# Order of work in the selective scan: softplus tail two sequences behind, B and C projected in slot 1, four state buffers

## What was changed

In the first block `absolute` is issued for sequence b-2 in place of b, with the last two behind the loop. In the second block the state buffers `hs` become four, and the wait of `scan` on `hc_done` and that of `weight` on `summed` are gone. The projection of B and C moves from slot 6 to slot 1, `high_part` from slot 7 to 1, `rest_part` from slot 8 to 3, `low_parts` from slot 8 to 7, and the two waits that guard `ps_m` are set to match.

```diff
                     for b in range(SEQS):
                         if b + 2 < SEQS:
                             norm(b + 2)
-                        absolute(b)
+                        if b >= 2:
+                            absolute(b - 2)
+                    absolute(SEQS - 2)
+                    absolute(SEQS - 1)
...
-            hs = [isb(f"hs{i}", [P, NS, SEQ]) for i in range(2)]
+            hs = [isb(f"hs{i}", [P, NS, SEQ]) for i in range(4)]
...
                     def project_bc(b):
                         need(pe, rest_ready, b)
-                        need(pe, x_added, b - 1)
+                        need(pe, x_added, b - 2)
...
                     def out_proj(b):
                         pe.wait_ge(gated, G * b + G)
-                        need(pe, rest_ready, min(b + 2, SEQS))
+                        need(pe, rest_ready, min(b + 3, SEQS))
...
-                        if at == 6 and b + 1 < SEQS:
+                        if at == 1 and b + 1 < SEQS:
                             project_bc(b + 1)
...
-                        if k % PER == 7 and k // PER + 1 < SEQS:
+                        if k % PER == 1 and k // PER + 1 < SEQS:
                             high_part(k // PER + 1)
...
                     def scan(k):
                         dve.wait_ge(dA_ready, k + 1)
                         dve.wait_ge(dBu_done, k + 1)
-                        need(dve, hc_done, k - 1)
-                        nc.vector.tensor_tensor_scan(hs[k % 2][:, :, :].rearrange("p j l -> p (j l)"), ps_dA[k % 2][:, :],
+                        nc.vector.tensor_tensor_scan(hs[k % 4][:, :, :].rearrange("p j l -> p (j l)"), ps_dA[k % 2][:, :],
...
                     def weight(k):
                         dve.wait_ge(c_made, k + 1)
                         dve.wait_ge(scan_done, k + 1)
-                        need(dve, summed, k + 1 - RING)
                         nc.vector.tensor_tensor(hc[k % RING][:, :, :].rearrange("p j l -> p (j l)"), ps_C[k % 2][:, :],
-                                                hs[k % 2][:, :, :].rearrange("p j l -> p (j l)"), ALU.mult).then_inc(hc_done, 1)
+                                                hs[k % 4][:, :, :].rearrange("p j l -> p (j l)"), ALU.mult).then_inc(hc_done, 1)
...
-                        if at == 8 and b + 1 < SEQS:
+                        if at == 3 and b + 1 < SEQS:
                             rest_part(b + 1)
...
-                        if at == 8 and b + 1 < SEQS:
+                        if at == 7 and b + 1 < SEQS:
                             low_parts(b + 1)
```

## The computation

```python
# x: (16, 256, 128), H = 8 heads, N = 16 states, K = 4 taps, R = 8, Di = 32
xz = einsum('hbld,hed->hble', heads(layernorm(x)), in_proj_w)
u, z = xz[..., :Di], xz[..., Di:]
uc = silu(conv_b + sum over k of shifted(u, k) * conv_w[:, :, k])
dt, Bm, Cm = split(einsum('hbld,hed->hble', uc, x_proj_w), R, N, N)
delta = softplus(einsum('hblr,hdr->hbld', dt, dt_proj_w) + dt_proj_b)
A = -exp(A_log)
# for every step l of the sequence:
h = exp(delta * A) * h + (delta * uc) * Bm
y = sum over n of h * Cm
out = einsum('hblo', (y + uc * D) * silu(z), out_proj_w)
x = x + out
```

## Where the time went without the edit

| what | value |
|---|---|
| median of 3 runs | 5016.1 us (5014.97 to 5018.5) |
| profiled execution: time, span | 5018.44 us, 5016.5 us |
| mean granted TensorE clock | 0.95 |
| busy: PE, DVE, ACT, POOL | 4480.6, 3639.1, 3302.5, 3573.0 us |
| first scan to last scan (start) | 164.0 to 736.2 us |

### Profiler output for the unedited kernel

The page is one execution under the profiler, slowest core; times in us unless marked ns, Lnnn a source line. Parts: engine busy times, 40 slices in busy tenths (PEclk is TensorE's granted clock), DMA queues, the critical chain, the costliest instruction groups (busy, mean ns, idle before and its releaser), DMA issues. The chain is left out here.

```text
span 5016.5 us, 122905 instructions
## 1 busy us (share of the span) xinstructions
PE 4480.6 (89%) x46344; PEld 3232.7 (64%) x46344; DVE 3639.1 (73%) x6997; ACT 3302.5 (66%) x6248; POOL 3573.0 (71%) x2862
## 2 busy tenths in 40 slices
PE   6677775679938999999999999999999999999996
PEld 4455554467716777677767777677776777677774
DVE  2688884466547777777777777787877777777774
ACT  2666552246616777777777777777777777777774
POOL 0566651121058898889888888889898989889892
PEclk8799997889969999999999999999999999999998
DMA  0000000033211111111111111111111111111111
GB/s 22 10 13 10 13 7 9 12 59 60 41 55 38 38 31 37 44 47 31 39 43 32 46 33 37 44 47 31 38 37 44 39 39 31 43 39 31 38 31 52
DMA packets 184909, 174.62 MB, mean 35 GB/s; under 512 B 127244, under 2 KB 167445, under 8 KB 173464
## 3 DMA queue, kind: packets, MB, share of 16 engines
q1 hardware_dynamic: 181272, 166.56, 14.0%
q10 hardware_dynamic: 3072, 0.40, 0.1%
HBM read 23.91 MB, written 4.22 MB: 6 GB/s over the span
## 5 line engine op out<-in xcount | busy, mean ns | idle before, releaser
L1737 PE MATMUL l_ps_w<-l_Wqkv,l_sT 128*128 128x512 f32 x2304 | 1205.5, 612 | 43.8 <-DVE l_t L2076 40.3
L2227 POOL TENSOR_TENSOR l_qk<-l_qk,l_t 128x512 f32<-128x512 f32 x768 | 972.9, 1272 | 346.7 <-DVE l_t L2076 346.5
L2238 POOL TENSOR_TENSOR l_rn<-l_n,l_half 128x16 f32<-128x16 f32 x384 | 1159.1, 3018 | 32.0
L2247 POOL TENSOR_TENSOR l_qk<-l_qk,l_rn 128x512 f32<-128x512 f32 x768 | 816.1, 1072 | 21.3
L1926 ACT ACTIVATE l_sq<-l_ps_w 128x512 f32<-128x512 f32 x768 | 460.7, 600 | 428.1 <-PE l_ps_w L1737 425.7
L2061 DVE TENSOR_REDUCE l_n<-l_sq 128x8 f32<-128x512 f32 x768 | 503.9, 677 | 22.2 <-ACT l_sq L1926 22.1
L2074 DVE TENSOR_TENSOR l_qk<-l_ps_w,l_ownq 128x512 f32<-128x512 f32 x384 | 263.5, 686 | 344.4 <-ACT l_sq L1926 343.5
L1747 PE MATMUL l_ps_t<-ident,l_qk 128*128 128x128 f32 x3072 | 478.2, 279 | 33.3 <-POOL l_qk L2247 16.2
L1737 PEld LDWEIGHTS l_ps_w<-l_Wqkv,l_sT 128*128 128x128 f32 x2304 | 380.2, 192 | 187.1 <-DVE l_t L2076 68.7
L1747 PEld LDWEIGHTS l_ps_t<-ident,l_qk 128*128 128x128 f32 x3072 | 344.9, 141 | 222.5 <-issue 117.8
L1763 PEld LDWEIGHTS l_ps_s<-l_kT,l_qz 128*64 128x64 f32 x12288 | 425.2, 139 | 29.7 <-issue 1.0
(11 more groups left out here) (289 smaller groups left out, 10182.3 us busy)
## 6 DMA issues: line engine op xcount, KB each, us to landing
l_Vs<-l_V SPq DMA_DIRECT2D x96, 768.0 KB, 5.3
l_Vs<-l_V SPq DMA_DIRECT2D x96, 128.0 KB, 5.3
l_Wqkv<-in_w_qkv_dram SPq DMA_DIRECT2D x12, 768.0 KB, 4.7
m_stack<-m_T SPq DMA_DIRECT2D x192, 32.0 KB, 1.9
a_qs<-a_qs SPq DMA_DIRECT2D x96, 64.0 KB
a_ks<-a_ks SPq DMA_DIRECT2D x32, 192.0 KB
l_xs<-X SPq DMA_DIRECT2D x96, 64.0 KB
l_xf<-X SPq DMA_DIRECT2D x96, 64.0 KB
```

What stands on the lines that cost most here:

```text
L1737: nc.tensor.matmul(ps_w[j % 2][:, :], sT[:, t * P:t * P + P], Wqkv[:, c * CH:c * CH + CH], start=True, stop=True).then_inc(qkv_made, 1)
L2227: nc.gpsimd.tensor_tensor(qk[:, 4 * t + c, :], qk[:, 4 * t + c, :], t2[c % 2][:, :], ALU.add).then_inc(roped, 1)
L2238: nc.gpsimd.tensor_tensor(rn[:, t, heads], n2[:, t, heads], half[:, :], ALU.pow).then_inc(powed, 1)
L2247: nc.gpsimd.tensor_tensor(v, v, rn[:, t, HC * c:HC * c + HC].unsqueeze(2).to_broadcast([P, HC, D]), ALU.mult).then_inc(scaled, 1)
```

## Expected

The prediction took TensorE to become the limit of the projection stage and VectorE to pace the scan stage. Savings of 45 us and 84 us made 129 us, so 4887 us, range 4855 to 4925.

## On the chip

New time over old: 0.9692, so faster.

The changed kernel takes 4862.23 us (median of 4 runs, 4858.45 to 4864.19) against 5015.94 us (4 runs, 5014.97 to 5018.5), a ratio of 0.9692 with a 95% interval of 0.9675 to 0.9709: 153.7 us less. The profiled execution took 4863.69 us, its span is 4861.8 us, and the mean granted TensorE clock rose from 0.950 to 0.962.

The account below looks back on a forecast made before the run.

Parts of the forecast that it names:

- Projection stage: Projection stage: absolute taken two sequences behind lets the norm run ahead, so TensorE becomes the limit; 45 us less.
- The clock's part: Projection stage: 34.5 us less at unchanged TensorE clock, some 50 us less if steady work keeps the clock up.
- GpSimd's stall: Scan stage: earlier rest and low parts remove most of 69 us of VectorE's waits for GpSimd and the decay.
- The give-back: Scan stage: work crowded into slots 1 to 4, with ScalarE's state copy behind it, costs 1.5 us a sequence, 23 us.
- The state buffers: Scan stage: four buffers remove the scan's wait for the preceding weight, 0.2 us in 192 of 256 units, 38 us.
- The way to a slower kernel: Scan stage: TensorE's clock falls from 0.92 to half, about 814 us against 576, about 5220 us in all; chance 0.02.

## Looking back

### Why the prediction was right, and which terms were mis-sized

The kernel became 153.7 us faster (5015.94 to 4862.23 us), and 129 us had been forecast with a range of 4855 to 4925 us, which holds the time near its fast end. The profiled executions, from which the stages are read, differ by 154.7 us. The main cause is that VectorE, the pacing engine of the scan stage, no longer waits for GpSimd once a sequence, nor for the decay behind that: with only the slots of the projection of B and C and of its three parts moved, the scan stage fell from 572.2 to 504.6 us, 67.6 us. Next come the serial chain of the projection stage, 52 us, and the wait of the scan for the multiplication before it, 37 us.

- Projection stage. The prediction said that `absolute`, standing ahead of the next norm in VectorE's list, tied every sequence to the end of the one before, and that taking it two sequences behind leaves TensorE as the limit. That change alone brought the first scan from 164.0 to 111.8 us and the kernel to 4964.16 us. The term was set at 45 us and measured 52: between 34.5 us (unchanged clock) and 50 us (full clock) a middle was taken, and the stage went a little past the far end, since a sequence takes 3.64 us and not the 3.9 us reckoned, with TensorE busy 48.00 of 48.00 us at a granted clock of 1.00.
- The clock's part was an assumption then and is shown now. In the changed kernel the granted clock of the stage rose from 0.79 to 0.95, and the same matmuls took 58.29 us in place of 80.17; some 19 of these 21.9 us are the clock, an estimate, and 3 us a closer overlap of the matmuls. With the kernel before left as it was, its chain too, and only TensorE's gaps filled by matmuls whose results nobody uses, the granted clock of 36 to 130 us rose from 0.79 to 0.96, a sequence took 6.26 us in place of 7.73 on average (34.84 to 135.39 us of VectorE's timeline of before, 13 sequences, so 19 us in all), and the kernel was 13.6 us faster with more work. The profiles show TensorE's two levels, 1.2 and 2.4 GHz: one sequence's products with the taps take 2.00 us at a granted clock of 1.00, and 3.79 us in a sequence of before whose stretch (41 to 50 us) was granted 0.62 on average. TensorE had stood still for 2.40 us just before that sequence, and for 2.17 to 2.40 us before each of the later ones. The Trainium skill, page "TensorE: Matmul & The Clock Gate", section "Part 1: The HAM clock gate", says that the throttled clock is the default and that activity releases it; the filled gaps agree with that.
- GpSimd's stall. The prediction said that GpSimd stands 4.81 us for the rest part, then makes the low parts, and that VectorE pays with 3.21 us and, behind that, with waits for the decay, 69 us in all. With the slots alone moved, 0.3 us of these waits were left. In the changed kernel it made no difference to put the low parts one slot later again (4861.32 us), so it was the early rest part, together with the projection and the high part, which had to move ahead of it; how much earlier they had to stand was not tried.
- The give-back was the mis-sized term. The prediction gave 23 us back, 1.5 us a sequence, for the projection, the sums and the output projection crowded into slots 1 to 4. It measured 0.3 us in all with the old pace of 1.94 us, and 5.3 us in 16 waits with the new pace of 1.71 us, a third of a microsecond a sequence. ScalarE does wait 1.00 us for the projection and then takes 0.58 us for the high part, but the scan behind that starts only 0.34 us late: ScalarE's lead takes up the rest. Moving the slots was so set at 69 - 23 = 46 us and measured 67.6, 21.6 us more. With the 7.4 us more of the projection stage, 0.8 us less from the state buffers and 2.5 us more in the rest of the program, that makes the 25.7 us by which the 154.7 us of the profiles exceed the 129.
- The state buffers. The prediction set 38 us, 0.2 us in 192 of 256 units, for the wait of the scan on the multiplication just before it, and the step between the two did shrink by 0.21 us: the gap of 0.12 us closed, and the scan now starts 0.09 us before the multiplication ends. With four buffers and without the waits, and nothing else changed, the scan stage lost 33.7 us; on top of the slots it was 37.2 us (504.6 to 467.4), and putting the one wait of the scan back into the changed kernel cost it 37.5 us. Alone the gain is less, as in 26 of 193 places the scan had another wait to sit out anyway. Four buffers buy nothing by themselves; they make it safe to leave out the wait.
- The way to a slower kernel was a fall of TensorE's clock in the scan stage. It went the other way, from 0.92 to 1.00, as the gaps of some 4 us that TensorE had in each stall (4.14 us in the one before 332.35 us) went: with the slots alone moved it was 0.99, with the state buffers alone, where the stalls stay, 0.91.

The parts measured alone give 51, 68 and 31 us in the medians, 150 of 153.7 us: they are nearly independent. Why the rest of the program took 2.5 us longer in the profile after stays open; over all the profiled kernels that part lies between 4277.5 and 4284.6 us, with 4280.3 us before.

### What to carry to other kernels

When an engine stands still once per round in a steady pipeline, look at where in its neighbours' lists the producer stands: here moving such steps to earlier slots took 67.6 us from the scan stage with no work less. On the pacing engine, count the waits on its own preceding instruction as work, 0.2 us each here, and pay for their removal in buffers if SBUF has room. A step that joins the end of a pipeline to its beginning (here the absolute value ahead of the next norm) costs the chain and, here on TensorE, the clock as well, and two rounds of distance took both away.

### What the runs showed of the hardware

A wait of VectorE on its own instruction just before cost about 0.2 us, though the engine works through its list in order. The step from the multiplication (0.67 us) to the scan is 0.79 or 0.80 us with the wait, in 192 of 193 places, and 0.58 or 0.59 us without it, in 178 of 193, where the scan starts 0.09 us ahead of the recorded end of the multiplication. The Trainium skill, page "VectorE: DVE Perf Modes", section "The DRAIN you can't avoid", reports that eight chained VectorE copies took as long with a semaphore after each as with one after the last, so that the semaphore costs nothing extra. Here both kernels signal a semaphore after each instruction, and what differs is the wait on it ahead of the scan: that wait cost 37.5 us of a stage of 504.9 us, and for this pair of instructions the measurement decides.

Extra matmuls with no use made a kernel 13.6 us faster, since the gaps that they filled, about 2.4 us in each sequence, had held TensorE's granted clock at 0.79 in that stage.
